# New step orders for five engines in the two attention groups of a four-layer attention chain

## The chip, the cores and the metric

The kernel runs on all 8 cores of one Trainium2 chip. Each core computes 4 of the 32 batch rows, with its own copy of the weights, and no core waits for another. The metric is the device time of the slowest core in microseconds (us).

## What is computed

Four layers run one after the other on a state `x` of 112 tokens x 256 values per batch row, with a context of 375 tokens x 256. All attention has 16 heads of 16 values. Cut to what matters:

```python
def attend(q, k, v, mask): softmax(q @ k.T / 4 + mask) @ v        # per head
# L0: cross attention, weights rounded to -1, 0, 1 times their mean absolute value
x = x + attend(ln(x) @ T(Wq), ctx @ T(Wk), ctx @ T(Wv)) @ T(Wo) + bo
# L1: masked self attention, masked cross attention, then experts
x = x + attend(rms(x), rms(x), rms(x), mask1) ; x = x + attend(rms(x), ctx, ctx, mask2)
x = x + shared_ffn(rms(x)) + sum(gate_e * ffn_e(rms(x)) for e in 8)
# L2: cross attention on a normalised context, then a feed-forward part of width 1024
x = x + attend(ln(x), ln(ctx), ln(ctx)) ; x = x + gelu(ln(x) @ w1 + b1) @ w2 + b2
# L3: causal self attention, cross attention, feed-forward part of width 1024
```

## The kernel before

Every float32 operand of a product is kept as a high and a low part of a shorter type, and a product of two such operands is three matmuls (two where the weights are the rounded ones of L0). `build()` calls a preparation, then `layers()` for the first group, the experts of L1, `layers()` for the second group, and stores `x`.

**Groups and units.** A group is a list of attention and feed-forward parts, and a unit is one batch row in one part, so each part is four units. Group 1 has L0 (units 0 to 3), the self attention of L1 (4 to 7) and its cross attention (8 to 11). Group 2 has L2 (0 to 3), its feed-forward part (4 to 7), the self attention of L3 (8 to 11), its cross attention (12 to 15) and the feed-forward part (16 to 19).

**Steps.** The work of a unit is cut into steps, named `NAME k.g`: part `k` of the step, unit `g`. Each engine has one function with a branch for each name. On TensorE (PE): XT is the transpose of the normalised state (L1338), K, V, Q and O are the projections (L199), BQ and BO are biases (L731, L1372), S is a head's scores, queries by keys, for their maximum (L1450), NM transposes the maxima (L1460), T is the scores again, keys by queries (L1476, L1482), AV is probabilities times values (L1499). VectorE (DVE) has STAT (L1173, the normalised state `xn`), XL, QL and KL (L1262, L1255, L1275 or L1277, the low parts of a transposed state, of Q and of K), S (L1220, the maximum over the 375 scores of a head), NMD (L1231), CN (L344, a normalised piece of context), BW and W (bias and weight preparation), and MM and ANS (masks). ScalarE (ACT) has XT (L1025), QH and K (L1034, L1051, L1054, L1059, the high parts), V (L1066), T (L1082, the exponential), AV (L1089). GpSimd (POOL) has CS (L964 and L966, the context's two parts) and STAT.

**Transfers.** All transfers of the groups are issued by SyncE (SP), in one queue. K and Q are laid out anew by way of DRAM: KD and QD (L923, three transfers each, 376 KB each for a context's K, 112 KB each for Q) write a scratch, KR (L931, 1504 KB for a context) and QR (L938, two of 224 KB) read it back as `kS` and `qS`, which S and T use. A read waits until its write has landed. CL loads context (L329, 375 KB), ML a mask (L880, L882), WL and WX weights (L905 to L911), FL the first expert weights `w1f` and `w2f` (L888, 1024 KB each).

**What sets the order.** The table `ORDERS` holds, for each group and each engine, one string of step names. Each engine works through its string from left to right and waits in front of a step until what the step needs is there. The waits themselves are derived from the data, whatever the table says, so an engine that waits holds up everything that stands behind that step in its string, and a DMA wait on SP holds up the transfers behind it. Projections and transposes on PE share a ring of four banks of the accumulator memory (psum) in PE's order. S has two banks of its own and T has two, so S of head k waits until DVE has reduced head k-2.

Of the kernel before, what the change touches and what calls it, by code (L numbers as in the profile page):

```python
# [347 lines left out]
def prepare(nc, t, m, sg):  # L348
# [4 lines left out]
    with ExitStack() as st:  # L353
# [153 lines left out]
        "sp": """FL0.1 QD0.0 KD0.0 ML0.4 QR0.0 KR0.0 QD0.1 CL0.2 ML0.5 KD0.1 QR0.1 KR0.1 QD0.2 CL0.3 KD0.2 QR0.2 KR0.2  # L507
            WL0.4 QD0.3 KD0.3 QR0.3 KR0.3 KD0.4 CL0.8 QD0.4 ML0.6 KR0.4 CL0.9 QR0.4 QD0.5 KD0.5 QR0.5 KR0.5 ML0.7
            ML0.8 WL0.8 KD0.6 QD0.6 KR0.6 QR0.6 ML0.9 KD0.7 QD0.7 KR0.7 QR0.7 KD0.8 CL0.10 KR0.8 QD0.8 ML0.10 QR0.8
            KD0.9 QD0.9 KR0.9 QR0.9 KD0.10 CL0.11 KR0.10 QD0.10 ML0.11 QR0.10 KD0.11 KR0.11 QD0.11 QR0.11 WX0.8""",  # L510
        "pool": """VC0.0 CS0.1 CS0.2 STAT0.0 STAT0.1 CS0.3 STAT0.2 STAT0.3 STAT0.4 STAT0.5 RT0.0 RT0.1 RT0.2 STAT0.6 RT0.3
            STAT0.7 RT0.4 CS0.8 CS0.9 STAT0.8 STAT0.9 RT0.5 RT0.6 CS0.10 CS0.11 RT0.7 STAT0.10 STAT0.11 RT0.8 RT0.9
            RT0.10 RT0.11""",
        "act": """W0.0 XT0.0 QH0.0 K0.0 K1.0 XT0.1 V0.0 V1.0 V2.0 XT0.2 QH0.1 K0.1 K1.1 QH0.2 V0.1 V1.1 V2.1 XT0.3 NMS0.0
            K0.2 T0.0 T1.0 T2.0 T3.0 T4.0 T5.0 K1.2 NMS1.0 AV0.0 T6.0 T7.0 T8.0 T9.0 T10.0 T11.0 NMS0.1 AV1.0 V0.2
            T0.1 T1.1 T2.1 T3.1 V1.2 V2.2 QH0.3 K0.3 K1.3 NMS1.1 T4.1 T5.1 T6.1 T7.1 OT0.0 T8.1 T9.1 T10.1 W0.4 T11.1
            AV0.1 AV1.1 NMS0.2 V0.3 XT0.4 T0.2 W1.4 W2.4 V1.3 V2.3 OT0.1 K0.4 NMS1.2 T1.2 T2.2 T3.2 T4.2 T5.2 T6.2
            T7.2 T8.2 T9.2 T10.2 T11.2 AV0.2 NMS0.3 V0.4 AV1.2 XT0.5 T0.3 T1.3 T2.3 T3.3 T4.3 OT0.2 K0.5 NMS1.3 T5.3
            T6.3 T7.3 T8.3 T9.3 T10.3 T11.3 NMS0.4 AV0.3 AV1.3 T0.4 NMS1.4 T1.4 OT0.3 V0.5 XT0.6 T2.4 W3.4 T3.4 AV0.4
            AV1.4 K0.6 NMS0.5 T0.5 T1.5 OT0.4 NMS1.5 XT0.7 V0.6 T2.5 K0.7 T3.5 AV0.5 AV1.5 W0.8 W1.8 W2.8 XT0.8  # L520
            NMS0.6 V0.7 T0.6 K0.8 K1.8 T1.6 OT0.5 NMS1.6 T2.6 T3.6 AV0.6 AV1.6 V0.8 V1.8 V2.8 NMS0.7 K0.9 K1.9 OT0.6
            T0.7 T1.7 NMS1.7 XT0.9 AV0.7 T2.7 T3.7 AV1.7 V0.9 V1.9 V2.9 K0.10 NMS0.8 OT0.7 T0.8 T1.8 T2.8 K1.10 T3.8
            T4.8 NMS1.8 T5.8 T6.8 T7.8 T8.8 T9.8 XT0.10 W3.8 T10.8 AV0.8 NMS0.9 T11.8 T0.9 T1.9 V0.10 V1.10 AV1.8
            T2.9 T3.9 K0.11 V2.10 K1.11 NMS1.9 T4.9 T5.9 T6.9 T7.9 T8.9 T9.9 AV0.9 T10.9 XT0.11 T11.9 AV1.9 NMS0.10
            OT0.8 T0.10 T1.10 T2.10 V0.11 T3.10 T4.10 NMS1.10 T5.10 T6.10 V1.11 T7.10 T8.10 T9.10 V2.11 T10.10 T11.10
            NMS0.11 AV0.10 AV1.10 T0.11 T1.11 OT0.9 T2.11 T3.11 T4.11 NMS1.11 T5.11 T6.11 T7.11 T8.11 T9.11 T10.11
            T11.11 OT0.10 AV0.11 AV1.11 OT0.11""",
# [1497 lines left out]
```

How the kernel before makes its waits and increments, by code:

```python
            @block.sync  # L262
            def _(sp):
                sp.dma_start(out.rearrange("b s d -> s b d"), m["x"][:, :, :]).then_inc(sg["x_out"], 16)
                sp.wait_ge(sg["x_out"], 16)
# [33 lines left out]
def wide_steps(dve, sg, name, var, tiles, out):  # L299
    for n, step in enumerate(WIDE_STEPS):
        if n:
            dve.wait_ge(*sg.at(name, 0, n))
        root_step(dve, step, var, tiles, slice(0, var.shape[1]), out).then_inc(sg[name], 1)
        yield step
# [71 lines left out]
        @block.sync  # L377
        def _(sp):
            for i in W_ORDER:
                sp.dma_start(m["w"][:, i, :, :], t["attn_w"][0][:, i, :, :]).then_inc(sg[f"w_in{i}"], 16)
                if i == V_:
                    load_context(sp, t, m, sg, 0, 0, False)
            sp.dma_start(m["x"][:, :, :], t["x"].rearrange("b s d -> s b d")).then_inc(sg["x_in"], 16)
            sp.wait_ge(*sg.at("zeros_set", 0))
            for par in range(2):
                for b in range(2):
                    sp.dma_start(t["q_scratch"][par, b, 0:16].rearrange("r j s -> (r j) s"), zeros[:, :])\
                        .then_inc(sg["q_zeroed"], 16)
            sp.wait_ge(*sg.at("q_zeroed", 0))
            sp.wait_ge(*sg.at("k_masked", 0))
            sp.wait_ge(*sg.at("x_in", 0))
            load_context(sp, t, m, sg, 1, 1, False)
# [57 lines left out]
        @block.tensor  # L450
        def _(pe):
            pe.wait_ge(*sg.at("ones_set", 0))
            for half in range(2):
                pe.wait_ge(*sg.at("absum_set", 0, 2 * half + 2))
```

## Time and profile before

The timed runs are 774.19, 774.86 and 778.87 us, with a median of 774.86. The profiled execution itself took 770.58 us. Its span, from the first to the last instruction of its slowest core, is 768.6 us.

| quantity | before |
| --- | --- |
| median of the timed runs | 774.86 us |
| profiled execution | 770.58 us |
| its span (slowest core, all cores) | 768.6 us (758.6 to 768.6) |
| PE busy | 672.9 us, 88% |
| DVE busy | 489.6 us, 64% |
| ACT busy | 418.1 us, 54% |
| POOL busy | 95.6 us, 12% |
| DMA | 111.48 MB, q1 (SP's queue) 48.0% of 16 engines' span |
| mean granted TensorE clock over the cores | 0.938 to 0.952 |

PE is TensorE's matmuls, which are counted apart from its weight loads. A share is taken over the span, in which the stages differ: the preparation ends at about 26 us, group 1 goes to about 262 us, the experts to about 469 us, and group 2 to about 764 us. A granted clock of 1.00 is the higher of TensorE's two levels (2.4 GHz) and 0.50 the lower (1.2 GHz); a value between them is a mix over time.

### The profile page before, as it was taken

The numbers are of one execution on the slowest core, as the hardware profiler recorded it, in microseconds if no ns is written. First come the engines' busy times: TensorE is split into PE (matmuls) and PEld (weight loads), VectorE is DVE, ScalarE is ACT, GpSimd is POOL, SyncE is SP. The second block draws the span as 40 slices with busy tenths as digits, with TensorE's granted clock in tenths as the row PEclk, the third lists the DMA queues.
The fourth block names the chain that finished last, engine by engine and source line by source line (L and its number), as shares of the span: only waits on it lengthen the run. The fifth ranks groups of instructions, "written<-read, shape, count | busy, mean of one in ns | idle before, by whom it ended". The sixth has DMA issues, their size and how long they took to land. (4 is left out here: it accounts for less than half of the span.)

```text
span 768.6 us, 14809 instructions; the slowest of 8 cores (758.6 to 768.6 us)
## 1 busy us (share of the span) xinstructions
PE 672.9 (88%) x5440; PEld 585.1 (76%) x5440; DVE 489.6 (64%) x1267; ACT 418.1 (54%) x856; POOL 95.6 (12%) x141
## 2 busy tenths in 40 slices
...
GB/s 187 162 259 226 230 167 146 196 185 240 243 192 80 19 133 165 91 115 113 96 118 120 33 1 117 242 232 180 205 2 1 175 139 190 277 180 259 58 1 25
DMA packets 90103, 111.48 MB, mean 145 GB/s; under 512 B 65528, under 2 KB 82288, under 8 KB 84464
## 3 DMA queue, kind: packets, MB, share of 16 engines
q1 hardware_dynamic: 89072, 108.77, 48.0%
...
## 5 line engine op out<-in xcount | busy, mean ns | idle before, releaser
L1450 PE MATMUL psum<-kS,qS 128*112 128x376 f32 (+1 forms) x384 | 113.2, 368 | 17.3 <-DMA kS<-k_scratch 3.8
L1476 PE MATMUL psum<-qS,kS 128*125 128x224 f32 (+1 forms) x448 | 92.2, 310 | 10.3 <-ACT qS L1095 3.1
L1476 PEld LDWEIGHTS psum<-qS,kS 128*125 128x125 f32 (+1 forms) x448 | 72.9, 198 | 24.3 <-ACT L0P L1082 5.8
L1450 PEld LDWEIGHTS psum<-kS,qS 128*112 128x112 f32 x384 | 60.4, 187 | 38.4 <-DVE L2mx L1220 12.0
L1220 DVE TENSOR_REDUCE L2mx<-psum 112x1 f32<-112x375 f32 x128 | 66.1, 544 | 35.2 <-PE psum L1450 33.3
L1082 ACT ACTIVATE L2P<-psum 125x448 f32<-125x448 f32 (+1 forms) x112 | 57.0, 544 | 27.9 <-PE psum L1476 22.5
L1082 ACT ACTIVATE L0P<-psum 125x448 f32<-125x448 f32 (+1 forms) x112 | 58.3, 544 | 25.4 <-PE psum L1482 15.9
L1644 ACT ACTIVATE MOEhH<-MOEhf 128x448 fp32r<-128x448 f32 x72 | 41.1, 573 | 52.8 <-PE psum L199 51.0
L1770 DVE TENSOR_TENSOR MOEhL<-MOEhf,MOEhH 128x448 fp32r<-128x448 f32 x72 | 44.3, 620 | 31.5 <-ACT MOEhH L1644 30.5
L1216 DVE CUSTOM_DVE_ANT_0 L0junk<-psum,L0mb 112x112 f32<-112x112 f32 (+1 forms) x128 | 47.1, 407 | 15.4 <-PE psum L1450 14.7
L1635 ACT ACTIVATE MOEhf<-psum 128x448 f32<-128x448 f32 x72 | 38.2, 542 | 20.3 <-PE psum L199 15.7
L1220 DVE TENSOR_REDUCE L0mx<-psum 112x1 f32<-112x375 f32 x64 | 33.2, 543 | 21.3 <-PE psum L1450 20.7
L1764 DVE TENSOR_TENSOR MOEhf<-MOEhf,psum 128x448 f32<-128x448 f32 x64 | 38.9, 619 | 7.6 <-ACT MOEhf L1635 4.6
L1095 ACT ACTIVATE qS<-psum 16x448 fp32r<-16x448 f32 x48 | 25.3, 526 | 21.0 <-PE psum L1460 20.6
L199 PE MATMUL psum<-w1Hodd,cH 128*125 128x256 f32 x96 | 31.1, 328 | 3.6 <-PEq L1550 3.6
L199 PE MATMUL psum<-cH,w1Hodd 128*128 128x376 f32 x64 | 27.0, 422 | 7.2 <-POOL cL L966 3.3
L199 PE MATMUL psum<-MOEhnH,MOEw1Heven 128*128 128x448 f32 x80 | 30.5, 382 | 0.0
L199 PE MATMUL psum<-MOEhnL,MOEw1Heven 128*128 128x448 f32 x80 | 30.2, 378 | 0.0
L199 PE MATMUL psum<-MOEhnH,MOEw1Leven 128*128 128x448 f32 x80 | 30.1, 377 | 0.0
L199 PE MATMUL psum<-MOEhH,MOEw2Heven 128*128 128x448 f32 x80 | 29.9, 373 | 0.0
L199 PE MATMUL psum<-w1Hodd,cL 128*125 128x256 f32 x96 | 29.7, 313 | 0.0
L199 PE MATMUL psum<-MOEhL,MOEw2Heven 128*128 128x448 f32 x80 | 29.4, 367 | 0.0
...
## 6 DMA issues: line engine op xcount, KB each, us to landing
kS<-k_scratch SPq DMA_DIRECT2D x16, 1504.0 KB, 8.1
...
w1f<-ffn_w_dram SPq DMA_DIRECT2D x9, 1024.0 KB, 9.2
w2f<-ffn_w_dram SPq DMA_DIRECT2D x9, 1024.0 KB, 6.3
...
attn_w<-attn_w_dram SPq DMA_DIRECT2D x5, 1024.0 KB, 7.0
...
```

What stands on the lines that cost most here:

```text
L199: ins = pe.matmul(out, lhsT[a], rhs[b], start=first and n == 0, stop=last and n + 1 == len(pairs))
L1082: act.activation(P[0:y.KS, i, kt, 4 * quad:4 * quad + 4, :], PS[0:y.KS, k % 2, 0:4 * S].rearrange("p (j s) -> p j s", j=4), ACT.Exp)\
L1095: act.activation(qS[0:16, un.par, 4 * k:4 * k + 4, 0, :], PS[0:16, BANK["NM", k, un.g], 0:S].unsqueeze(1).broadcast_to([16, 4, S]), ACT.Id ...
L1216: ins = dve.tensor_tensor_reduce(out=junk[:, k % 2, j * y.KEYS:(j + 1) * y.KEYS], in0=sc, in1=mb[:, un.par, 0:y.KEYS], scale=1.0, scalar=- ...
L1220: ins = dve.reduce_max(mx[:, h:h + 1], sc, AX.X)
L1450: ins = pe.matmul(PS[0:S, 2 + k % 2, n * y.KP:(n + 1) * y.KP], qS[:, un.par, h // 2, h % 2, :], kS[:, un.par, h // 2, 0:y.KP], start=n == ...
L1476: ins = pe.matmul(PS[0:y.KS, k % 2, 2 * S * n:2 * S * (n + 1)], kS[:, un.par, j, kt * y.KS:(kt + 1) * y.KS], qS[:, un.par, j, :, :], start ...
L1635: act.activation(hf[:, k % 4, :], PS[:, k % 4, 0:TOK], ACT.Silu).then_inc(sg["h_act"], 1)
L1644: act.activation(hT[0][:, k, :], hf[:, k % 4, :], ACT.Identity).then_inc(sg["h_hi"], 1)
L1764: dve.tensor_tensor(hf[:, k % 4, :], hf[:, k % 4, :], PS[:, 6 + p % 2, 0:TOK], ALU.mult)\
L1770: dve.tensor_tensor(hT[1][:, k, :], hf[:, k % 4, :], hT[0][:, k, :].bitcast(F32), ALU.subtract)\
```

## The change

Only the table `ORDERS` changes. Every engine has the same steps as before, in both groups, and no step does anything else. The table takes one line less, so all code below it has a number one lower (L1450 becomes L1449). Two lines of the diff, SP in group 1:

```diff
-        "sp": """FL0.1 QD0.0 KD0.0 ML0.4 QR0.0 KR0.0 QD0.1 CL0.2 ML0.5 KD0.1 QR0.1 KR0.1 QD0.2 CL0.3 KD0.2 QR0.2 KR0.2
+        "sp": """CL0.2 ML0.4 ML0.5 QD0.0 KD0.0 QR0.0 QD0.1 KR0.0 KD0.1 QD0.2 QR0.1 KR0.1 CL0.3 KD0.2 WL0.4 QR0.2 KR0.2
```

The orders of PE at the start of group 1, in step names, are these. Before: BQ0.0 XT0.0 K0.0 K1.0 Q0.0 Q1.0 XT0.1 V0.0 XT0.2 Q0.1 V1.0 V2.0 Q1.1 K0.1 K1.1 BO0.0 Q0.2 Q1.2, then S0.0 to S3.0, V0.1, S4.0 S5.0, V1.1 V2.1, S6.0 S7.0 S8.0, XT0.3. Now: BQ0.0 XT0.0 K0.0 K1.0 Q0.0 Q1.0 V0.0 V1.0 XT0.1 V2.0 BO0.0 XT0.2 ANY0.4 Q0.1 Q1.1 V0.1 K0.1 V1.1 V2.1 K1.1 XT0.3 Q0.2 Q1.2 K0.2, then S0.0 S1.0, K1.2, and S2.0 to S8.0 in a row.

ACT at the start of group 1, before (`w1Hodd` is the high part of a weight, `L0xH` that of the transposed state, `L0qHL` Q, `L0kf` and `w2Hodd` K of unit 0, `L0vA` V):

```order
L753 ACTIVATE w1Hodd<-attn_w,quart 128x256 x2
L1025 ACTIVATE L0xH<-psum 128x224
L1034 ACTIVATE L0qHL<-psum,bias 128x112 x2
L1051 ACTIVATE L0kf<-psum,col,gamma 128x376
L1054 ACTIVATE w2Hodd<-L0kf 128x376
L1051 ACTIVATE L0kf<-psum,col,gamma 128x376
L1054 ACTIVATE w2Hodd<-L0kf 128x376
```

And now:

```order
L1024 ACTIVATE L0xH<-psum 128x224
L752 ACTIVATE w1Hodd<-attn_w,quart 128x256 x2
L1050 ACTIVATE L0kf<-psum,col,gamma 128x376
L1053 ACTIVATE w2Hodd<-L0kf 128x376
L1050 ACTIVATE L0kf<-psum,col,gamma 128x376
L1053 ACTIVATE w2Hodd<-L0kf 128x376
L1033 ACTIVATE L0qHL<-psum,bias 128x112 x2
```

Both halves of K now stand ahead of Q, and the transposed state ahead of the weight.

SP at the start of group 1, before:

```order
L888 DMA w1f<-ffn_w_dram 128x2048
L888 DMA w2f<-ffn_w_dram 128x2048
L923 DMA q_scratch<-L0qHL 128x2x112 x3
L923 DMA k_scratch<-w2Hodd 128x2x376 x3
L880 DMA L0mi<-maskL1S_dram 112x112
L882 DMA L0miT<-maskTL1S_dram 112x112
L938 DMA qS<-q_scratch 64x8x112 x2
L931 DMA kS<-k_scratch 128x3008
L923 DMA q_scratch<-L0qHL 128x2x112 x3
```

And now, behind two masks and a piece of context:

```order
L922 DMA q_scratch<-L0qHL 128x2x112 x3
L922 DMA k_scratch<-w2Hodd 128x2x376 x3
L937 DMA qS<-q_scratch 64x8x112 x2
L922 DMA q_scratch<-L0qHL 128x2x112 x3
L930 DMA kS<-k_scratch 128x3008
L922 DMA k_scratch<-w2Lodd 128x2x376 x3
```

The expert weights have left the front, and the write of unit 1's Q now stands ahead of the read of unit 0's K. The expert weights are now here, behind the K of unit 3 and ahead of the K of unit 4:

```order
L922 DMA k_scratch<-w2Lodd 128x2x376 x3
L937 DMA qS<-q_scratch 64x8x112 x2
L930 DMA kS<-k_scratch 128x3008
L887 DMA w1f<-ffn_w_dram 128x2048
L887 DMA w2f<-ffn_w_dram 128x2048
L922 DMA k_scratch<-w2Hodd 128x2x112 x3
```

DVE at the start of group 2, before (`L2xn` is the normalised state of a unit, `L2xL` the low part of its transpose, `w2f` a normalised piece of context, `w2Lodd` K of unit 1):

```order
L344 TENSOR_SCALAR w2f<-ctx,cmv,crs 125x256 x3
L1173 TENSOR_SCALAR L2xn<-x_all,mv,rs 112x256 x2
L344 TENSOR_SCALAR w2f<-ctx,cmv,crs 125x256 x2
L1262 TENSOR_TENSOR L2xL<-psum,L2xH 128x224
L1140 TENSOR_TENSOR row<-psum,row 112x256
L1255 SCALAR_TENSOR_TENSOR L2qHL<-psum,bias,L2qHL 128x112 x2
L1277 SCALAR_TENSOR_TENSOR w2Lodd<-psum,bias,w2Lodd 128x376
L344 TENSOR_SCALAR w2f<-ctx,cmv,crs 125x256 x2
L1173 TENSOR_SCALAR L2xn<-x_all,mv,rs 112x256
L1262 TENSOR_TENSOR L2xL<-psum,L2xH 128x224
```

And now:

```order
L1139 TENSOR_TENSOR row<-psum,row 112x256
L344 TENSOR_SCALAR w2f<-ctx,cmv,crs 125x256
L1172 TENSOR_SCALAR L2xn<-x_all,mv,rs 112x256
L344 TENSOR_SCALAR w2f<-ctx,cmv,crs 125x256 x2
L1261 TENSOR_TENSOR L2xL<-psum,L2xH 128x224
L344 TENSOR_SCALAR w2f<-ctx,cmv,crs 125x256 x2
L1172 TENSOR_SCALAR L2xn<-x_all,mv,rs 112x256
L1261 TENSOR_TENSOR L2xL<-psum,L2xH 128x224
L344 TENSOR_SCALAR w2f<-ctx,cmv,crs 125x256
L1254 SCALAR_TENSOR_TENSOR L2qHL<-psum,bias,L2qHL 128x112 x4
```

The low part of unit 0 has moved ahead of a piece of context, and that of unit 1 ahead of unit 1's K and of the low part of Q.

## Rows read from the trace of the kernel before

**Rows 1.** Busy time by stretch: start:end and length, engines (instructions), TensorE clock, DMA share, GB/s
```profile
26.00:57.00 31.00, 21.90 (x94) 20.52 (x95) 11.03 (x26) 10.08 (x23) 4.12 (x5) 0.95 0.83 235
57.00:115.00 58.00, 50.32 (x485) 41.34 (x484) 41.31 (x103) 38.57 (x83) 10.39 (x14) 0.91 0.70 209
...
469.00:523.00 54.00, 43.38 (x228) 37.99 (x229) 30.13 (x59) 21.50 (x46) 8.98 (x10) 0.68 0.75 230
...
640.00:740.00 100.00, 94.25 (x973) 79.97 (x973) 67.22 (x154) 64.96 (x141) 15.70 (x21) 0.97 0.57 176
```

**Rows 2.** Waits of PE, 26 to 262 us: us in total, times, longest
```profile
PE psum L1450 <- DMA kS<-k_scratch: 3.8, 1, 3.8
...
PE psum L1338 <- DVE L0xn L1173: 2.7, 1, 2.7
PE psum L1450 <- DVE L0mx L1220: 2.7, 8, 0.5
PE psum L1450 <- DMA qS<-q_scratch: 2.5, 4, 1.1
...
PE psum L199 <- POOL cL L966: 2.0, 2, 1.6
PE psum L1450 <- issue: 1.8, 1, 1.8
```

**Rows 3.** Waits of PE, 469 to 763 us
```profile
PE psum L199 <- DVE L2xL L1262: 6.6, 3, 2.8
...
PE psum L1450 <- DVE L2mx L1220: 3.5, 8, 1.2
```

**Rows 4.** Timeline of PE, start of group 1: start, length, line, operation, [idle before]
```profile
36.37 0.64 PE L1338 MATMUL psum<-ident,L0xn 112*128 112x112 f32 x2 [2.70 <-DVE L0xn L1173]
...
42.43 0.41 PE L199 MATMUL psum<-L0xH,w1Lodd 128*128 128x112 f32 x1
44.44 0.68 PE L199 MATMUL psum<-cH,w1Hodd 128*128 128x376 f32 x1 [1.59 <-POOL cL L966]
...
49.26 0.28 PE L199 MATMUL psum<-L0xH,w1Lodd 128*128 128x112 f32 x1
53.31 0.40 PE L1450 MATMUL psum<-kS,qS 128*112 128x376 f32 x1 [3.77 <-DMA kS<-k_scratch]
```

**Rows 5.** Timeline of ACT, start of group 1
```profile
33.71 0.60 ACT L1034 ACTIVATE L0qHL<-psum,bias 128x112 fp32r<-128x112 f32 x2 [4.62 <-PE psum L199]
```

**Rows 6.** Timeline of SP, start of group 1
```profile
43.70 0.36 SPq L931 DMA_DIRECT2D kS<-k_scratch  x1
45.04 2.60 SPq L923 DMA_DIRECT2D q_scratch<-L0qHL  x3
```

**Rows 7.** Line L931 (reads of K), 24 to 62 us: issue to landing
```profile
DMA to landing us min/median/max: 8.8/9.1/9.5
```

**Rows 8.** Line L923 (writes of Q and K), the same stretch
```profile
DMA to landing us min/median/max: 2.0/7.8/8.8
```

**Rows 9.** Timeline of DVE in unit 0's maxima
```profile
55.05 0.99 DVE L1220 TENSOR_REDUCE L0mx<-psum 112x1 f32<-112x375 f32 x2
```

**Rows 10.** Timeline of PE: matmuls of 376 columns that wait for nothing
```profile
83.89 0.33 PE L199 MATMUL psum<-cL,w1Hodd 128*128 128x376 f32 x1
84.06 0.34 PE L199 MATMUL psum<-cH,w1Hodd 128*128 128x376 f32 x1
```

**Rows 11.** Timeline of DVE, start of group 2
```profile
475.92 2.38 DVE L344 TENSOR_SCALAR w2f<-ctx,cmv,crs 125x256 f32<-125x256 f32 x2 [1.81 <-DMA ctx<-ctx_dram]
478.22 0.38 DVE L1262 TENSOR_TENSOR L2xL<-psum,L2xH 128x224 fp32r<-128x224 f32 x1
...
485.19 0.38 DVE L1262 TENSOR_TENSOR L2xL<-psum,L2xH 128x224 fp32r<-128x224 f32 x1
```

**Rows 12.** The page: DMA issues, the last number is us to landing
```profile
kS<-k_scratch SPq DMA_DIRECT2D x16, 1504.0 KB, 8.1
...
w1f<-ffn_w_dram SPq DMA_DIRECT2D x9, 1024.0 KB, 9.2
```

More of the change, by code:

```diff
@@ L506 @@
     "L0": {
-        "sp": """FL0.1 QD0.0 KD0.0 ML0.4 QR0.0 KR0.0 QD0.1 CL0.2 ML0.5 KD0.1 QR0.1 KR0.1 QD0.2 CL0.3 KD0.2 QR0.2 KR0.2
[L508 to L512, printed above, removed]
-            RT0.10 RT0.11""",
@@ L514 @@
[L514 to L527, printed above, removed]
@@ new lines @@
+        "sp": """CL0.2 ML0.4 ML0.5 QD0.0 KD0.0 QR0.0 QD0.1 KR0.0 KD0.1 QD0.2 QR0.1 KR0.1 CL0.3 KD0.2 WL0.4 QR0.2 KR0.2
+            QD0.3 ML0.6 KD0.3 QR0.3 KR0.3 FL0.1 KD0.4 QD0.4 ML0.7 KR0.4 QR0.4 CL0.8 QD0.5 KD0.5 CL0.9 QR0.5 KR0.5
+            ML0.8 WL0.8 KD0.6 QD0.6 KR0.6 QR0.6 KD0.7 QD0.7 KR0.7 QR0.7 KD0.8 ML0.9 KR0.8 QD0.8 CL0.10 QR0.8 KD0.9
+            QD0.9 ML0.10 QR0.9 KR0.9 KD0.10 CL0.11 KR0.10 QD0.10 ML0.11 QR0.10 KD0.11 WX0.8 KR0.11 QD0.11 QR0.11""",
+        "pool": """VC0.0 CS0.1 STAT0.0 STAT0.1 STAT0.2 STAT0.3 CS0.2 CS0.3 STAT0.4 STAT0.5 RT0.0 RT0.1 RT0.2 STAT0.6 RT0.3
+            STAT0.7 CS0.8 RT0.4 RT0.5 STAT0.8 STAT0.9 CS0.9 RT0.6 CS0.10 STAT0.10 RT0.7 CS0.11 STAT0.11 RT0.8 RT0.9
+            RT0.10 RT0.11""",
```

271 lines of the change are left out of this document (142 added, 129 removed).

## The prediction

> **What bounds the kernel now.** I read the busy time by stretch first, then PE's waits, then the timelines at the two starts of a group. PE is the engine with the most work in every stretch [rows 1]: in the two long attention stretches it is busy 50.32 of 58.00 us and 94.25 of 100.00 us, while DVE, the next, has 41.31 and 67.22. What PE executes doesn't change, so only its idle time and its clock can. Two stretches stand out: 26 to 57 us, where PE is busy 21.90 of 31.00 us and the DMA engines have a share of 0.83, and 469 to 523 us, with 43.38 of 54.00, a DMA share of 0.75 and a granted clock of 0.68. They are the starts of the two groups, where no other unit's work fills a gap. The waits of PE name the causes. In group 1 the first scores wait 3.8 us for `kS`, a transpose waits 2.7 for `xn`, K of unit 1 up to 1.6 for POOL's `cL`, four scores wait 2.5 in all for `qS`, one gap of 1.8 has no releaser, and eight scores wait 2.7 in all for a maximum [rows 2]. In group 2 three projections wait 6.6 us for `L2xL` and eight scores 3.5 for a maximum [rows 3].
>
> **Start of group 1.** The transpose at 36.37 had waited for `xn`, which DVE made behind the low parts of Q and K [rows 4]; now DVE makes it before them. V0.0 and V1.0 also stand ahead of the transpose on PE, and cover it should it be late. The 2.7 us go, at no cost elsewhere, since STAT0.1 is work that DVE does anyway. POOL's cast of the next context waits until PE has used the last piece with V2.0. That now comes earlier, and V0.1 stands ahead of K0.1, so I take the 1.6 at 44.44 as gone too. PE's work in front of S0.0, which ended at about 49.5 [rows 4], would then end 4.3 earlier, at 45.2.
>
> The first scores still need `kS`. On ACT K no longer stands behind Q, which it did for 4.62 us of waiting [rows 5]. That alone buys little, because SP now has unit 1's Q write (QD0.1) in front of unit 0's K read (KR0.0). QD0.1 was issued at 45.04, after the K read at 43.70 [rows 6]. Its Q was finished on PE just after 42.43 [rows 4]. In the new order PE reaches that point 2.7 earlier, less about 1 for the two short steps put in front (BO0.0, ANY0.4), and ACT and DVE have nothing older to do in between. I put QD0.1 at about 42.5, its three issues at 1.4, and so the K read at about 43.9, as early as before. It was 9.5 us in the queue, behind Q's read and two masks [rows 7]; the masks are now earlier. With the 8.1 of the median K read [rows 12] it lands at 52.0, and S0.0 starts 1.3 earlier than 53.31. The bounds are nothing and the whole 3.8.
>
> The rest of the wait is filled. V0.1, V1.1, V2.1 (12 matmuls of 256 columns), XT0.3 and K0.2 (four of 376) now stand ahead of S0.0. 376 columns take 0.17 us at the higher clock [rows 10], so 256 take 0.12, and these steps 1.4 + 0.3 + 0.7 = 2.4 there, and twice that, 4.8, at the lower. From 45.2 they end at 50.0 at the latest, before `kS` lands. Where they stood before, between the first scores, they cost between 2.4 and 4.8; I take 3.2, near the lower end, as the clock of 57 to 115 is 0.91 [rows 1]. Against it, S2.0 to S8.0 now run without filling. DVE takes 0.99 for two maxima [rows 9], one every 0.46, and PE 0.34 for the two matmuls of a head, so seven heads lose 0.12 each, 0.8 us. **Start of group 1: -(1.3 + 3.2 - 0.8) = -3.7.** Bounds: 0, if DVE or the queue sets the pace behind it, and -8.1, all three waits.
>
> **Transfers in group 1.** FL0.1 (2 MB) leaves the front, where it delayed nothing: the first write of this stretch landed in 2.0 us [rows 8]. The 1 MB of the next weights (WL0.4) now stands in front of unit 2's reads, the expert weights behind unit 3's read, and the load of later weights (WX) in front of the last K read. The waits at stake are the 2.5 for `qS` and the 1.8 without a releaser [rows 2]. Units 2 and 3 have more PE work between the end of the scores that free their buffer and their own first scores, so I take a third of the 4.3: **-1.5**, bounds 0 and -4.3.
>
> **Other short waits of group 1.** The remaining waits on ACT and DVE are many and short; the eight for a maximum, 2.7 us together, are typical [rows 2]. The maxima and masks of units 1, 2, 4 and 5 are made earlier, which helps, and the scores stand in longer rows, which costs. **-1.5**, bounds -5 and +5, about twice those eight.
>
> **Start of group 2.** `L2xL` of unit 0 was made at 478.22, behind two pieces of context that had waited 1.81 and then took 2.38 [rows 11]. It now stands before them, and that of unit 1 (485.19) before its K's low part. Two of the three waits, 2.8 or a bit less each, go: 5.6. But K and Q must still pass the queue, whose share is 0.75 there, before the first scores, so about half is given back as a new wait on `qS` at S0.0. **-3**, bounds 0 and -5.6.
>
> **Rest of group 2.** The same kind of reshuffle; the scores of L3's cross attention stand in longer rows and those of L2 are as they were. **+1**, bounds -4 and +6.
>
> **Sum.** -3.7 - 1.5 - 1.5 - 3 + 1 = -8.7 against the profiled execution of 770.58, so 761.9. The median of the timed runs is 4.3 above that execution, which gives **766 us** for the median after.
>
> **Rivals.**
>
> A, nothing comes of it. The starts are bound by the queue and by DVE, and what PE gains there it waits for later. For it: the DMA share of 0.83 [rows 1], and a K read that I don't find issued earlier. Against: PE's 2.7 and 6.6 are waits on DVE steps that were late only by their place. Only a third of the sum stays: 772.
>
> B, slower: long rows of scores. With S steps behind one another PE runs at DVE's pace, 0.12 lost per head. There are 12 cross-attention units of 16 heads, 192 heads, so at most 23 us, of which 6.2 stand already [rows 2, 3]: +17. And many short gaps could bring the clock of the stretch 640 to 740 from 0.97 down towards the 0.91 of 57 to 115 [rows 1], some 6 us more. Place: L3's cross attention and units 0 to 3. It decides once over 70 more heads (8.7 / 0.12) run uncovered. With all of it, against -10.5 (the sum without its two terms of this kind, 0.8 and 1), 770.58 - 10.5 + 23 + 4.3 = 787; with two thirds, 780. Against it: most heads keep a T, V or K between them.
>
> C, larger gain by the clock. In 469 to 523 the clock is 0.68, so the lower level holds for some two thirds of the time, and in 57 to 115, at 0.91, for a fifth [rows 1]. At the higher level throughout PE's 43.38 would be shorter by up to 14 us, and the 50.32 by about 5. If half of it comes with the shorter waits, 766 - 9 = 757. Against it: 57 to 115, with PE busy for 50.32 of 58.00 us, still shows 0.91, so a PE with few gaps doesn't have it in full either. The Trainium skill, "TensorE: Matmul & The Clock Gate", Part 1, says that the clock is doubled after sustained activity and halved after idleness; by that rule a start without the waits of 3.8 and 2.8 stays at the higher level and this rival holds, which the trace so far bears out only in part.
>
> D, the queue isn't one. If small transfers pass large ones, it doesn't matter which stands first on SP. The terms that hang on it (1.3 at the first K read and 1.5) vanish: 769. Against it: unit 1's Q writes of 112 KB, issued right behind the K read, took up to 8.8, as long as the read of 1504 KB (9.5), where an empty queue gave 2.0 [rows 7, 8]. The Trainium skill, "DMA: Bandwidth & Descriptors", section on queues, rings and completion order, says that a copy is split over up to 16 rings and that nothing orders copies across them; by that, small ones could land early.
>
> **How the numbers follow.** My forecast 0.46, A 0.18, B 0.13, C 0.17, D 0.06. The likeliest one's own range is 760 to 772. The range of 753 to 779 leaves out the larger half of B and the far end of C. About 1% is what a measurement can tell from no change, so faster is below 767.1 and slower above 782.6. Faster is C and two thirds of my forecast, 0.48; slower is more than half of B, 0.1; the rest, 0.42, is the same.
>
> **What would show it.** Right: no wait for `xn` before the second transpose, S0.0 at about 52 after a wait for `kS` under 3 us, the K read issued near 44, `L2xL` gone from the waits at 478 and 485 with a wait for `qS` before the first scores of group 2, and PE idle time down by about 9 us over all. Wrong: a K read issued well before 43 or after 46; waits for a maximum or for an exponential well above 12 us in all (B); a clock above 0.8 in the start of group 2 (C); the write of unit 4's K landing more than 9 us, the time of `w1f` [rows 12], after the expert weights are issued, and scores of unit 4 that wait for it.

## Result and profile after

The changed kernel takes 765.0 us (median of 4 runs, 762.63 to 776.2), the kernel before, on the same chip, 776.17 (774.19 to 778.87). The highest of the four, 776.2, ran with a lower granted clock on one die, and the ratio of 0.987, with a 95% interval of 0.982 to 0.992, is that of the fast runs alone. The forecast was 766. That is closer than its parts deserve. Group 1 won 11 us where 6.7 were expected, and what follows it lost nearly 7 where 2 were to be won. And the two profiled executions, 770.58 and 765.74 us, are only 4.8 us apart: the sum of the prediction stood at 761.9 for the second, 3.8 too low, and the 4.3 us that it added because the median before was so much above the profiled execution were not there after the change (median 765.0, profiled execution 765.74). The median came out right in part by luck.

The page of the changed kernel, its first lines and the first of the chain that ended last:

```profile
span 763.7 us, 14813 instructions; the slowest of 8 cores (748.6 to 763.7 us)
PE 675.0 (88%) x5440; PEld 583.1 (76%) x5440; DVE 494.1 (65%) x1267; ACT 421.6 (55%) x860; POOL 101.0 (13%) x141
...
PE 27%; DMA 4%; ACT 3%; DVE 3%; issue 2%; SPq 0%; POOL 0%; ACTq 0%; DVEq 0%
```

PE executes the same 5440 matmuls and its idle time falls from 768.6 - 672.9 = 95.7 to 763.7 - 675.0 = 88.7 us, while its busy time rises by 2.1. ACT has 860 instructions. The kernel before had 856 on its page. A change that only orders steps should not add an instruction, and the place where these four stand turns out to hold the largest error of the prediction.

Busy time by stretch, changed kernel, where the stretches of [rows 1] are answered, and the last one (columns as there):

```profile
26.00:57.00 31.00, 22.28 (x112) 18.98 (x112) 14.83 (x34) 13.37 (x30) 8.83 (x10) 0.79 0.81 206
57.00:115.00 58.00, 54.00 (x564) 44.85 (x563) 44.22 (x108) 40.13 (x89) 5.18 (x8) 0.91 0.85 239
...
469.00:523.00 54.00, 46.70 (x351) 41.94 (x352) 32.36 (x69) 27.09 (x60) 4.99 (x5) 0.81 0.77 234
...
640.00:740.00 100.00, 91.70 (x902) 77.24 (x901) 63.13 (x138) 62.21 (x130) 17.05 (x21) 0.93 0.50 151
740.00:764.00 24.00, 16.58 (x117) 14.18 (x116) 9.78 (x19) 9.69 (x18) 2.53 (x4) 1.00 0.07 20
```

From 57 to 115 us PE does more (564 matmul records against 485) and the DMA share rises from 0.70 to 0.85. From 640 to 740 us it is busy for 91.70 us against 94.25, at a clock of 0.93 against 0.97, and the DMA share is 0.50 against 0.57.

Where the time goes shows at four landmarks: the first matmul of PE in group 1, the first of the experts' wide ones, the last K read of group 2, and the store of `x`. Timelines of PE and SP, kernel before, then changed:

```profile
26.38 1.84 PE L731 MATMUL psum<-col,attn_w 128*128 128x1 f32 x8 [7.32 <-PEq L353]
...
274.37 0.72 PE L199 MATMUL psum<-MOEhnH,MOEw1Heven 128*128 128x448 f32 x1
...
704.18 0.55 SPq L931 DMA_DIRECT2D kS<-k_scratch  x1
...
764.79 0.34 SPq L264 DMA_DIRECT2D out_dram<-x_all  x1
```

```profile
25.62 1.84 PE L730 MATMUL psum<-col,attn_w 128*128 128x1 f32 x8 [7.81 <-PEq L353]
...
262.86 0.72 PE L199 MATMUL psum<-MOEhnH,MOEw1Heven 128*128 128x448 f32 x1
...
690.91 0.34 SPq L930 DMA_DIRECT2D kS<-k_scratch  x1
...
759.96 0.34 SPq L264 DMA_DIRECT2D out_dram<-x_all  x1
```

Group 1 takes 247.99 before and 237.24 now, so -10.8. From the experts to the last K read it is 429.81 and 428.05, so -1.8. From there to the store it is 60.61 and 69.05, so +8.4. The last stretch is where the gain goes. This is the slowest core alone. The traces hold all eight, and the means of the eight say the same with less noise: group 1 243.9 and 232.6 us (-11.3), from the experts to the first scores of group 2 221.9 and 220.6 (-1.3), from there to the store 270.0 and 276.8 (+6.8), of which from the last K read to the store 60.9 and 68.8 (+8.0).

Its cause is on ScalarE. Timeline of ACT in that stretch, changed kernel:

```profile
721.90 1.28 ACT L1009 ACT_TABLE_LOAD   x1
723.20 0.58 ACT L1009 ACTIVATE L2hH<-w1f 128x448 fp32r<-128x448 f32 x1
723.68 0.56 ACT L1010 ACTIVATE w1f<-w1f 128x448 f32<-128x448 f32 x1
724.26 1.28 ACT L1081 ACT_TABLE_LOAD   x1
725.55 0.55 ACT L1081 ACTIVATE L2P<-psum 125x448 f32<-125x448 f32 x1
726.12 1.28 ACT L1009 ACT_TABLE_LOAD   x1
...
728.96 1.28 ACT L1081 ACT_TABLE_LOAD   x1
730.25 0.54 ACT L1081 ACTIVATE L2P<-psum 125x448 f32<-125x448 f32 x1
```

`L2hH` is the GELU of the feed-forward part (step G), `L2P` the exponential of the last attention unit (step T). The new order of ACT reads `T9.15 ... G0.16 T10.15 G1.16 HS0.17 T11.15 ... G0.17`, so it changes function five times, each time with a table load of 1.28 us. Before, all exponentials came first and there was one such load. PE waits for the last exponential, and its clock falls from 0.98 (725 to 730 us) to 0.50. The wait is 2.94 to 2.99 us on all eight cores. Behind it the same 48 matmuls take 2.47 us on five cores, and 1.36 to 1.56 us on three, where the clock falls later. PE at that place, and the two stretches of 5 us behind it:

```profile
730.85 2.47 PE L1498 MATMUL psum<-L2P,L2vA 125*32 125x112 f32 x48 [2.97 <-ACT L2P L1081]
```

```profile
730.00:735.00 5.00, 4.15 (x57) 3.82 (x58) 1.55 (x3) 2.12 (x6) 0.00 (x0) 0.50 0.00 0
735.00:740.00 5.00, 5.00 (x35) 4.83 (x35) 1.70 (x4) 0.36 (x1) 0.00 (x0) 0.83 0.00 0
```

### The profile page after: what moved, and what is told of

Its sections match the earlier page's. It is cut to its first block and busy times, and to the rows that moved or that the text cites. A ratio compares the mean times of both kernels' runs of the same rounds, so it can differ in the third digit from the quotient of the medians.

```text
span 763.7 us, 14813 instructions; the slowest of 8 cores (748.6 to 763.7 us)
## 1 busy us (share of the span) xinstructions
PE 675.0 (88%) x5440; PEld 583.1 (76%) x5440; DVE 494.1 (65%) x1267; ACT 421.6 (55%) x860; POOL 101.0 (13%) x141
## 5 line engine op out<-in xcount | busy, mean ns | idle before, releaser
L1449 PE MATMUL psum<-kS,qS 128*112 128x376 f32 (+1 forms) x384 | 113.3, 370 | 16.3 <-issue 4.3
L1449 PEld LDWEIGHTS psum<-kS,qS 128*112 128x112 f32 x384 | 62.5, 191 | 39.3 <-DVE L2mx L1219 12.4
L1215 DVE CUSTOM_DVE_ANT_0 L0junk<-psum,L0mb 112x112 f32<-112x112 f32 (+1 forms) x128 | 46.4, 407 | 11.6 <-PE psum L1449 10.8
L1219 DVE TENSOR_REDUCE L0mx<-psum 112x1 f32<-112x375 f32 x64 | 32.4, 543 | 15.0 <-PE psum L1449 14.2
L1498 PE MATMUL psum<-L2P,L2vA 125*32 125x112 f32 (+1 forms) x896 | 29.0, 269 | 4.9 <-ACT L2P L1081 4.5
L1498 PEld LDWEIGHTS psum<-L2P,L2vA 125*32 125x32 f32 (+1 forms) x896 | 21.5, 113 | 11.2 <-ACT L2P L1081 6.1
```

Of the source, the lines that this page charges most:

```text
L1215: ins = dve.tensor_tensor_reduce(out=junk[:, k % 2, j * y.KEYS:(j + 1) * y.KEYS], in0=sc, in1=mb[:, un.par, 0:y.KEYS], scale=1.0, scalar=- ...
L1219: ins = dve.reduce_max(mx[:, h:h + 1], sc, AX.X)
L1449: ins = pe.matmul(PS[0:S, 2 + k % 2, n * y.KP:(n + 1) * y.KP], qS[:, un.par, h // 2, h % 2, :], kS[:, un.par, h // 2, 0:y.KP], start=n == ...
L1498: ins = pe.matmul(PS[32 * j:32 * j + 32, b, e * S:(e + 1) * S], vA[0:y.KS, un.par, kt, head, :], P[0:y.KS, i, kt, h, :], start=kt == 0, st ...
```

## The experiments

Twelve kernels ran, in three sets of four, each set on a chip of its own beside the kernel before. The time of a kernel varies by some us from run to run and so does the time before, so the ratios carry intervals of 0.3 to 0.9% to either side. Differences between two experiments are therefore read from the traces where they can be, and called open where they can't. A mean over the eight cores is that of one profiled execution; the cores of an execution differ by up to 4 us (standard deviation), mostly by 2, so such a mean is good to about 1 us.

**Exponentials ahead of the GELU.** The changed kernel with one edit in ACT's order.

```diff
-            T9.15 HS1.16 XT0.17 G0.16 T10.15 G1.16 HS0.17 T11.15 AV0.15 XT0.18 HS1.17 AV1.15 OT0.15 G0.17 HS0.18 G1.17
+            T9.15 HS1.16 XT0.17 T10.15 T11.15 G0.16 G1.16 HS0.17 AV0.15 XT0.18 HS1.17 AV1.15 OT0.15 G0.17 HS0.18 G1.17
```

> The changed kernel, with one edit to ScalarE's order at the end of group 2: the last two exponentials of unit 15 (T10.15, T11.15) stand ahead of the first GELU of unit 16 (G0.16) again. Theory (table loads): the new order alternates exponential and GELU there and pays 5 ScalarE table loads of 1.28 us where the kernel before pays 1. TensorE waits 3.0 us for one of these exponentials and then runs some 10 us at the lower clock. Then this kernel has 4 loads fewer, the wait at 730.85 us is under 1 us, and it takes 4 to 7 us less than the changed kernel: about 760 us, ratio to before 0.98. Rival (the tail is lost to the order of the other engines, the loads lie beside it): within 1.5 us of the changed kernel, ratio 0.987.

Measured: 756.54 us, ratio 0.981 (0.973 to 0.990). SP's two landmarks of this kernel:

```profile
685.86 0.34 SPq L930 DMA_DIRECT2D kS<-k_scratch  x1
...
747.75 0.34 SPq L264 DMA_DIRECT2D out_dram<-x_all  x1
```

The last stretch takes 61.89 us, against 69.05 with the loads: 7.2 of the 8.4 us come back. On the mean of the eight cores it is 62.4 against 68.8, and from the first scores of group 2 to the store 269.8 against 276.8. The wait of 2.97 us is gone: the longest wait of PE for ACT that is left from 705 to 735 us is 0.4. Groups of ACT by line, the table loads of this kernel (the changed one has x4 and 5.1 us in each of these two rows):

```profile
L1081 ACT ACT_TABLE_LOAD x2 | 2.6, 1283 | 0.0
L1009 ACT ACT_TABLE_LOAD x2 | 2.6, 1283 | 0.0
```

The theory of the loads stands, with one limit. From 721.90 to 730.25 us ACT did four loads (5.1 us) and two GELU steps (about 1.0 us each) where the last exponential was due, and the edit takes both out of its way. What each is worth by itself isn't shown. The median is 8.5 us below the changed kernel's and the profiled execution 12, more than the 7.2, because this execution was also 6.0 us faster in group 1 with the same order there (more on that below). The intervals of the two ratios, 0.981 and 0.987, overlap; it is the stretch that shows the gain.

**Each group alone.** The kernel before with the new strings of all five engines in group 1, and the one with those of group 2; the first line of the change of the former:

```diff
     "L0": {
-        "sp": """FL0.1 QD0.0 KD0.0 ML0.4 QR0.0 KR0.0 QD0.1 CL0.2 ML0.5 KD0.1 QR0.1 KR0.1 QD0.2 CL0.3 KD0.2 QR0.2 KR0.2
+        "sp": """CL0.2 ML0.4 ML0.5 QD0.0 KD0.0 QR0.0 QD0.1 KR0.0 KD0.1 QD0.2 QR0.1 KR0.1 CL0.3 KD0.2 WL0.4 QR0.2 KR0.2
```

> The kernel before with the new orders of group 1 alone, on all five engines; group 2 as before. Theory from the two traces: group 1 gives all of the gain, its last projection ends 11 us earlier after its start is taken off, and group 2 keeps it: 764 to 766 us, ratio 0.985 or less, the experts' first matmul at about 263 us. Rival, the prediction's sum for group 1 (-6.7): about 769 us, ratio 0.991.

> The kernel before with the new orders of group 2 alone, on all five engines. Theory from the two traces: group 2 gains 3 to 4 us at its start and loses about 10 after it, most of it in the last 40 us, so 4 to 7 us slower than before, ratio 1.005 to 1.01. Rival, the prediction's sum for group 2 (-3 + 1): 2 us faster, ratio 0.997.

Measured: group 1 alone 760.76 us, ratio 0.984 (0.975 to 0.993); group 2 alone 777.94 us, ratio 1.007 (1.003 to 1.010). So group 1 has the whole gain, about 12 us, and group 2's orders cost about 5. In the second kernel PE waits 3.0 us for the same exponential, and the last stretch takes 68.5 us again. Both ratios are as expected from the traces, though the time of the first is below the 764 to 766 us that were named. The prediction's sum for group 2 (0.997) is outside the interval. That for group 1 (0.991) is inside it, and it is the traces that speak against it: group 1 takes 231.4 us there on the mean of the eight cores, 12.5 less than before, and 245.6 in the kernel with group 2 alone, where its order is the old one.

**Only the start of group 1, and only its first third.** The old orders behind a cut: on each engine the steps that the changed kernel had done by 52.5 us, or by 90 us, stand in the new order, and all others follow in the old. On PE around the first cut:

```diff
-K1.1 BO0.0 Q0.2 Q1.2 S0.0 S1.0 S2.0 S3.0 V0.1 S4.0 S5.0 V1.1 V2.1
+XT0.3 Q0.2 Q1.2 K0.2 S0.0 S1.0 S2.0 S3.0 S4.0 S5.0 S6.0 S7.0 S8.0
```

> The kernel before with the new order of group 1 up to the first two scores of unit 0 alone (on every engine the steps that the changed kernel had done by 52.5 us), and the old order of all that is left; the expert weights behind KR0.3 as in the changed kernel. Theory, the prediction's term for the start of group 1 (-3.7): the start alone brings 3 to 5 us, ratio about 0.994 to 0.996, and the rest of group 1's gain comes from the orders behind it. Rival: the start brings nearly all of it (unit 0 and unit 1 are only fed earlier), ratio 0.987 or less.

> The kernel before with the new order of group 1 up to 90 us (on every engine the steps that the changed kernel had done by then: units 0 and 1 and most scores of unit 2), and the old order of the rest; group 2 as before. The start alone (e5) brought nothing, the whole of group 1 (e2) a ratio of 0.984. Theory: the gain is made in the scores of units 0 and 1 (from 3 us at the first T of unit 0 to 9 at the last scores of unit 1), so this kernel has most of it, ratio 0.985 to 0.989. Rival (it is spread over all 12 units, and a cut gives back what was won up to it, as in e5): 0.995 or more.

Measured: start only 774.7 us, ratio 1.002 (0.999 to 1.005); to 90 us 770.7 us, ratio 0.996 (0.991 to 1.001). The start alone is worth nothing that can be measured, which neither the prediction nor the rival said, and the first third is at the edge of it. The first theory for each falls. The traces add where it goes. With the start alone the first T of unit 0 begins 32.4 us after the group's first matmul, against 36.0 in the kernel before (means of the eight cores), so 3.6 us are won by then, the size of the prediction's term. At the end of group 1 nothing is left of them: 244.6 us against 243.9. To 90 us it takes 241.5. Either the old order behind the cut can't use an earlier start, or the cut itself gives it back; the runs don't separate the two. Busy time from 52 to 80 us, kernel before, start only, and all of group 1 new:

```profile
52.00:80.00 28.00, 23.08 (x198) 18.71 (x199) 18.83 (x44) 15.85 (x32) 3.84 (x4) 0.88 0.83 232
```

```profile
52.00:80.00 28.00, 25.48 (x187) 18.85 (x187) 17.02 (x38) 14.00 (x29) 0.89 (x2) 0.70 0.67 200
```

```profile
52.00:80.00 28.00, 25.30 (x215) 19.10 (x215) 20.35 (x46) 16.86 (x36) 3.67 (x4) 0.92 1.01 279
```

With the start alone the DMA engines are less busy than before (0.67) and the clock is lower (0.70): the long row of scores comes, but the reads behind it hardly come earlier. The K read of unit 1 is issued at 56.43 us (59.88 before), that of unit 2 at 75.42 (75.69 before, 71.64 with all of the new order). With all of the new order the transfers run at a share of 1.01 in the same stretch. It is tempting to say that the gain is that of a queue kept full over three units. This isn't shown: the kernel of the first experiment has a share of 0.82 there, no more than the kernel before, and its group 1 is no slower. What is shown is that one shorter wait isn't the gain, and that with the cut at 90 us most of it is missing.

**The order of transfers in group 1.** The kernel of the first experiment with SP's old order, but with two masks in front, without which the new order of DVE can't run.

```diff
-        "sp": """CL0.2 ML0.4 ML0.5 QD0.0 KD0.0 QR0.0 QD0.1 KR0.0 KD0.1 QD0.2 QR0.1 KR0.1 CL0.3 KD0.2 WL0.4 QR0.2 KR0.2
+        "sp": """ML0.4 ML0.5 FL0.1 QD0.0 KD0.0 QR0.0 KR0.0 QD0.1 CL0.2 KD0.1 QR0.1 KR0.1 QD0.2 CL0.3 KD0.2 QR0.2 KR0.2
```

> The kernel e1 with SyncE's old order in group 1, but for the first two masks, which have to stand in front (VectorE's new order needs them before unit 0's K is done). All other engines keep their new orders. Theory 1 (the order of transfers carries a good part of group 1's gain): 4 to 8 us slower than e1, ratio about 0.989. Theory 2, the prediction's sizing of the transfers (-1.5 of -6.7): 1 to 2 us slower than e1, ratio about 0.983.

Measured: 763.93 us, ratio 0.987 (0.979 to 0.995), against 0.981 with SP's new order, on another chip: some 4 us, the low end of theory 1, though the intervals overlap. The traces are clearer: group 1 takes 237.5 us on the mean of the eight cores, against 230.7 with SP's new order and 243.9 before. So SP's order is worth about 7 us of group 1's 11 to 13 as long as the other engines have the new orders, and theory 1 stands. The DMA share from 52 to 80 us is 0.61 here, lower than the 0.83 of the kernel before, and group 1 is still 6.4 us shorter than there, which again speaks against the full queue as the whole gain. The trace shows one place of the loss. PE, K of unit 2:

```profile
54.44 0.68 PE L199 MATMUL psum<-cH,w1Hodd 128*128 128x376 f32 x1 [8.29 <-POOL cL L965]
```

The context of unit 2 (CL0.2) stands behind a Q write again, so POOL casts it late, and K0.2, which PE now has in front of the first scores, waits 8.29 us. The first scores begin 5.6 us later for it, on the mean of the eight cores. The new orders of PE and SP depend on each other.

**The expert weights at the front.** The changed kernel with FL0.1 first, and with FL0.1 behind CL0.2, ML0.4 and ML0.5.

```diff
-        "sp": """CL0.2 ML0.4 ML0.5 QD0.0 KD0.0
+        "sp": """FL0.1 CL0.2 ML0.4 ML0.5 QD0.0 KD0.0
```

> The changed kernel with the expert weights (FL0.1, 2 MB) put back to the front of SyncE's order. The prediction said that they delayed nothing there: within 1 us of the changed kernel, ratio about 0.987, the first K read issued at 41 to 42 us as before. Rival: Q and K of unit 0 are now written some 2 us earlier (at 32.9 and 34.4 us), into the weights' transfer that ended near 36, so the first K read and the first scores come 2 to 3 us later and the kernel is 1 to 3 us slower than the changed one.

> The changed kernel with the expert weights (FL0.1) near the front of SyncE's order, but behind the first context and the two masks. Theory: in e4 the weights cost time because the masks stood behind them, which VectorE now needs before the second half of unit 0's K (it waited 2.64 us for a mask there); with the masks ahead that wait is gone, the first scores start at 51 to 53 us instead of 56, and the time is that of the changed kernel, ratio 0.987. Rival (the weights also delay Q's and K's own writes, which come from 33 us on): the first scores start at 54 us or later, and the ratio is about that of e4, 0.992.

Measured: first 766.59 us, ratio 0.992 (0.988 to 0.996); behind the masks 764.24 us, ratio 0.987 (0.980 to 0.995). DVE and PE of the former, then PE of the latter:

```profile
37.13 0.22 DVE L1178 TENSOR_SCALAR L0m<-L0miT 112x112 bf16<-112x112 int32 x1 [2.64 <-DMA L0miT<-maskTL1S_dram]
...
55.41 0.83 PE L1449 MATMUL psum<-kS,qS 128*112 128x376 f32 x2
```

```profile
51.78 0.94 PE L1449 MATMUL psum<-kS,qS 128*112 128x376 f32 x2 [5.16 <-DMA kS<-k_scratch]
```

A mask of 49 KB waited behind 2 MB of weights, DVE waited 2.64 us for it with K's low part behind, and the first scores began at 55.41 us. With the masks ahead they begin at 51.78, beside 51.49 in the changed kernel, and the ratio is the changed kernel's. So the 2 MB themselves cost nothing that can be measured at the front, as predicted, but their place matters to the start: the new order of DVE asks for masks there. For the whole kernel the price is small and not clear of the intervals (0.992 and 0.987): with the weights first the first scores come 3.4 us later on the mean of the eight cores, and group 1 takes 233.7 us against 232.6. The rival in the first of these two expectations had a delay of the first scores right, though it came out larger than 2 to 3 us, and its mechanism wrong.

**The K read ahead of the Q write.** The kernel of the first experiment with two steps exchanged.

```diff
-QR0.0 QD0.1 KR0.0 KD0.1
+QR0.0 KR0.0 QD0.1 KD0.1
```

> The kernel e1 with SyncE's read of unit 0's K (KR0.0) ahead of the write of unit 1's Q (QD0.1) in group 1, as before. The prediction's step: the Q write holds the K read up, so the read would now be issued 2 to 5 us earlier, the first scores start as much earlier, and the kernel takes 1 to 3 us less than e1. Rival from the trace of the changed kernel (the read was issued at 41.33 us, 2 us after the Q write, when K's own write had landed): the read waits for that landing, its issue moves by under 1 us, and the time is that of e1.

Measured: 758.63 us, ratio 0.983 (0.977 to 0.989), beside 0.981. SP of the changed kernel and of this one, and PE of this one:

```profile
38.77 1.40 SPq L922 DMA_DIRECT2D q_scratch<-L0qHL  x3
41.33 0.34 SPq L930 DMA_DIRECT2D kS<-k_scratch  x1
```

```profile
40.42 0.34 SPq L930 DMA_DIRECT2D kS<-k_scratch  x1
```

```profile
48.94 0.94 PE L1449 MATMUL psum<-kS,qS 128*112 128x376 f32 x2 [0.89 <-DMA kS<-k_scratch]
```

The read moved by 0.9 us only, and by 0.7 against the kernel of the first experiment, where it was issued at 41.09. In the changed kernel and in this one SP had waited for K's own write to land (1.1 and 1.8 us); in the kernel of the first experiment the read followed right behind the Q write, without a wait. The scores did start 2.6 us earlier than in the changed kernel, and on the mean of the eight cores 1.7 earlier than in the kernel of the first experiment. Group 1 isn't faster for it (230.8 us against 230.7), which agrees with a start that is worth nothing by itself.

**Extra matmuls in the wait.** The kernel of the first experiment with work for PE that nobody reads, ahead of the first scores of each group.

```diff
                 elif st == "S":
+                    if k == 0 and un.g == 0:
+                        for _ in range(20):
+                            pe.matmul(PS[:, 2, 0:D], W(y, V_, 0, slice(0, 128))[0], W(y, V_, 0)[0], start=True, stop=True)
```

> The kernel e1 with 20 extra matmuls of 256 columns, whose result nobody reads, in front of the wait for the first scores of each group (some 2.4 us of TensorE at the higher clock, 4.8 at the lower). They add work and take nothing away; they only keep TensorE active while it waits for kS and qS. Theory (clock): the wait there is what drops the clock to the lower level for the 10 us behind it; filled, the clock of 50 to 65 us rises from 0.69 to over 0.85 and that of 484 to 509 from 0.80 to over 0.9, and 3 to 6 us are won: ratio about 0.976. Rival (the clock falls anyway, or transfers and VectorE set the pace there): same time as e1 or up to 3 us slower, 0.981 to 0.985.

Measured: 761.49 us, ratio 0.982 (0.973 to 0.990). Busy time from 50 to 65 us, without and with them:

```profile
50.00:65.00 15.00, 13.64 (x92) 10.07 (x92) 9.51 (x22) 7.14 (x15) 0.00 (x0) 0.69 0.84 256
```

```profile
50.00:65.00 15.00, 13.89 (x108) 10.42 (x106) 10.26 (x23) 7.66 (x16) 0.00 (x0) 0.89 0.94 259
```

The clock rose from 0.69 to 0.89, as the theory of the clock has it, and the kernel is no faster. The rival stands, but not because the clock was worth nothing. From the first scores to the first T it is 8.33 us on every core without the extra matmuls, and 6.49 to 6.78 us with them on seven cores, where they left a wait of 0.97 us at most; on the eighth PE still waited 3.49 us, and it is 8.34. So the higher clock gives back some 1.7 us there. The extra work takes it away again: the first scores begin 1.3 us later (26.3 us after the group's first matmul against 25.0), the first T at 33.1 against 33.3, and the whole of group 1 takes 234.9 us against 230.7, for which the runs show no cause. Nor is it the wait for `kS` that lowers the clock on the slowest core of the kernel of the first experiment: the clock is 1.00 from 44.0 to 45.6 us and 0.50 from 45.6 to 48.0, with PE busy for all of these 2.4 us, and the wait begins after that. The extra matmuls let it rise sooner. In the start of group 2 the clock stayed at 0.80 (484 to 509 us).

**Parts of group 2.** All of group 1 in the new order, and group 2 in the new order only up to unit 0's first scores, or up to unit 9's first T. On PE around the second cut:

```diff
-T0.9 T1.9 Q0.11 Q1.11 AV0.9 AV1.9 BT0.8 K0.11
+T0.9 T1.9 Q0.11 K0.11 Q1.11 BT0.8 AV0.9 T2.9
```

> The new order in all of group 1, the new order in group 2 up to the first two scores of unit 0 (steps done by 484.5 us in the changed kernel), and the old order of group 2 from there. Theory, the prediction's term for the start of group 2 (-3): 2 to 4 us faster than the kernel with the new group 1 alone (ratio 0.984), so about 0.980. Rival (what the start gains is given back at the first scores of units 0 and 1, since the transfers set their pace): the same as that kernel, 0.984.

> The kernel e1 with group 2 in the new order only up to the first T step of unit 9 (steps done by 612 us in the changed kernel) and in the old order from there. Theory: in the changed kernel the lead over the kernel before shrinks from 17 us at unit 10 to 12 us at unit 12, before the table loads, so the old order from there on keeps the lead: 3 to 5 us faster than e1, ratio about 0.976. Rival (the lead shrinks because of what has come before, not because of the order there, and e1 has taken out all of the loss): the same as e1, ratio 0.981.

Measured: start only 759.87 us, ratio 0.983 (0.977 to 0.988); to unit 9 756.69 us, ratio 0.979 (0.973 to 0.984). The four kernels with the new group 1 lie at 0.984 (old group 2), 0.983, 0.979 and 0.981 (all new, loads mended). None of these steps is clear of its interval, so what the new start of group 2 is worth, and whether the old order is better late in it, stays open. From the last K read to the store the kernel with the old order late takes 60.6 us (694.15 to 754.79 us), like the kernel before; the one with only the start new, which has the same old order there, takes 62.45, so a difference of 1 to 2 us in this stretch means nothing.

All kernels by stretch, means of the eight cores in us: group 1 (its first matmul to the experts' first), the experts (to the first scores of group 2), and the rest (to the store of `x`).

| kernel | group 1 | experts | rest |
| --- | --- | --- | --- |
| before | 243.9 | 221.9 | 270.0 |
| changed | 232.6 | 220.6 | 276.8 |
| exponentials ahead of the GELU | 230.7 | 220.1 | 269.8 |
| group 1 alone | 231.4 | 221.9 | 269.1 |
| group 2 alone | 245.6 | 219.3 | 277.0 |
| start of group 1 only | 244.6 | 221.3 | 270.4 |
| group 1 to 90 us | 241.5 | 220.9 | 269.8 |
| old transfer order | 237.5 | 220.3 | 269.8 |
| weights first | 233.7 | 220.1 | 275.9 |
| masks, then weights | 232.7 | 220.4 | 276.2 |
| K read first | 230.8 | 220.5 | 270.2 |
| extra matmuls | 234.9 | 221.6 | 269.4 |
| start of group 2 only | 231.7 | 220.0 | 270.2 |
| old order late | 231.6 | 220.2 | 268.0 |

The three kernels with the loads have a rest of 275.9 to 276.8 us beside a new group 1, and the one with group 2 alone has 277.0; the ten others lie between 268.0 and 270.4, with old orders or new ones.

## Why the prediction was right, and where it was not

**What bounds the kernel: right.** PE's waits fell, and the long stretches stayed PE's. The idle time fell by 7.0 us where "about 9" were expected, and 2.1 of them went into a longer busy time for the same matmuls, a term that the sum did not have.

**Start of group 1: the first scores came when forecast, two steps to them missed, and the gain did not carry through.** Waits of PE from 26 to 262 us, changed kernel, answering [rows 2]:

```profile
PE psum L1449 <- issue: 4.3, 3, 2.5
PE psum L1449 <- DMA kS<-k_scratch: 3.8, 1, 3.8
...
PE psum L1449 <- DVE L0mx L1219: 0.9, 4, 0.3
...
PE psum L199 <- POOL cL L965: 0.8, 1, 0.8
```

The wait for `xn` is gone, that for `cL` is down from 2.0 to 0.8. The first scores began at 51.49 us, where 52 had been said; 0.8 of the 1.8 us that this is earlier than before is a group that began earlier (25.62 against 26.38). But the K read was issued at 41.33, not near 44, and "a K read issued well before 43" was named as a sign against the step. Unit 1's Q write was issued at 38.77, 3.7 us earlier than I had worked out. One reason is PE's pace: from 30 us on matmuls of 112 columns follow at 0.11 us here, where before they followed at 0.21 until 43 us. The granted clock doesn't explain it, as both profiles have 1.00 from 30 to 40 us; what set the pace stays open. PE in the changed kernel:

```profile
30.36 0.27 PE L199 MATMUL psum<-L0xH,w1Lodd 128*128 128x112 f32 x1
30.47 0.27 PE L199 MATMUL psum<-L0xH,w1Hodd 128*128 128x112 f32 x1
```

The read then took 10.0 us and not the 8.1 taken:

```profile
DMA to landing us min/median/max: 8.4/9.2/10.0
```

So a read of 1504 KB in this stretch takes 8.4 to 10.0 us with or without a Q write or masks ahead of it; I had put part of it down to its place in the queue. The two errors cancel, which is luck. And the wait for `kS` is still 3.84 us, not under 3, because PE arrived early. The term (-3.7) had its size right up to the first T of unit 0, which the start alone brings 3.6 us earlier. What it had wrong is the step from there to the whole kernel: by itself the start brings nothing (ratio 1.002), and only with the orders behind it is there a gain.

**Transfers and the other waits of group 1 (-1.5 and -1.5): mis-sized.** Group 1 gained 10.8 us in the profiled execution (11.3 on the mean of the eight cores) and about 12 by the run with group 1 alone. SP's order stands for some 4 us in the medians and 6.9 in the traces, three to four times its term. The waits for a maximum fell from 2.7 to 0.9 and those for `qS` are gone from this list; the gaps without a releaser grew from 1.8 to 4.3.

**Start of group 2 (-3): right in kind, its size open.** DVE, low part of unit 0's and unit 1's state, then PE, the first scores:

```profile
463.34 0.39 DVE L1261 TENSOR_TENSOR L2xL<-psum,L2xH 128x224 fp32r<-128x224 f32 x1 [1.63 <-ACT L2xH L1024]
464.99 2.57 DVE L344 TENSOR_SCALAR w2f<-ctx,cmv,crs 125x256 f32<-125x256 f32 x2 [1.25 <-DMA ctx<-ctx_dram]
...
469.18 0.39 DVE L1261 TENSOR_TENSOR L2xL<-psum,L2xH 128x224 fp32r<-128x224 f32 x1 [0.90 <-ACT L2xH L1024]
```

```profile
482.96 0.97 PE L1449 MATMUL psum<-kS,qS 128*112 128x376 f32 x2 [2.32 <-DMA qS<-q_scratch]
```

The low part now stands ahead of the piece of context that waits for its transfer, and the predicted new wait for `qS` is there, with 2.32 us. The first scores come 497.08 - 482.96 = 14.1 us earlier, 2.6 more than the 11.5 by which the experts begin earlier. On the mean of the eight cores it is 1.3 more, less than half of the term.

**Rest of group 2 (+1): the step that failed.** "The same kind of reshuffle" left out that the order of ACT's steps decides how often its table is loaded. From the first scores of group 2 to the store the slowest core takes 267.71 us before and 277.00 now, so +9.3 (+6.8 on the mean of the eight), where +1 stood in the sum and +6 was its bound. The four loads are 5.1 us on ACT, and the place where they stand costs 7.2 in the last stretch, with PE's wait of 2.97 and the lower clock behind it. The two lines of ACT's string had all that was needed to see it.

**The rivals.** A (772) and B (780 and more) did not come: the waits for maxima fell in group 1 and stayed at 3.3 us in group 2. C's sign came: the clock from 469 to 523 us rose from 0.68 to 0.81, above the 0.8 that had been named, while that of 57 to 115 stayed at 0.91. Its gain did not come. The extra matmuls show that a higher clock shortens the first scores by some 1.7 us, and that this can be lost again in the work that buys it. D is not borne out: the order of the transfers mattered, by some 4 us in the medians and 6.9 in the traces, and a mask of 49 KB came late behind 2 MB. The Trainium skill, "DMA: Bandwidth & Descriptors", section on queues, rings and completion order, says that a copy is split over up to 16 rings and that a later descriptor may finish its write before an earlier one. The one place looked at shows no overtaking: with the weights first they were issued at 26.58 and 26.96 us and took 8.6 us at most, so they had landed by 35.6, and the mask issued at 29.76 let DVE go on only at 37.13.
